# Graph attention on one core: q and k of two batches per product, four wide moves per batch, another order at the end

### What is the reference?

```python
q = _heads(seq_inputs @ Wq + bq)          # 6 heads of 64
k = _heads(seq_inputs @ Wk + bk)
v = _heads(seq_inputs @ Wv + bv)
scores = jnp.einsum('bhqd,bhkd->bhqk', q, k) / np.sqrt(HEAD_SIZE)
bias = jnp.where(graph_mask, 0.0, NEG)[:, None]
probs = jax.nn.softmax(scores + bias, axis=-1)
ctx = jnp.einsum('bhqk,bhkd->bhqd', probs, v)
...
return ctx @ Wf + bf
...
x = _layernorm(x + _L0_gnn_ref(...), axis=-1)
```

### What does the change do?

q and k of batches 2m-1 and 2m are made together. A unit is one of q or k for one chunk, 512 columns, and a pair of batches has six. An odd slot makes the first three units of a pair and the even slot after it the other three; the first slot makes all six of batches 1 and 2, and batch 31 is done alone in two late slots. x is loaded and split two slots earlier. ScalarE's outputs and the low parts are 512 wide over a pair. The blocks lie in another order, so that four DMAs of 384 KB do what sixteen of 96 KB did; for it the transposes read every fourth column of the probabilities. The weights as loaded share their memory with the second `blocks` and `y`, there is one mask in place of two, and the loop is written out. At the end the contexts of batch 30 come ahead of all six turned heads, and the low parts of the context of batch 29 are made earlier.

```diff
+        def qk_place(i, h, n):
+            m, b = pair_of(n)
+            return UNITS * (2 * h + b if m % 2 == 0 else 2 * b + h) + i
+        def units_of(s):
+            if s == 0:
+                return [(0, 1), (1, 1)]
+            return [(0, (s + 3) // 2) if s % 2 else (1, (s + 2) // 2)] if s < B - 3 else []
...
                 for i in range(QUADS):
-                    for r in range(QUADS):
-                        sp.dma_start(to[r * BLOCK:(r + 1) * BLOCK, :, i].rearrange("p k h j b -> p k (h j b)"),
-                                     blocks[par][i * BLOCK:(i + 1) * BLOCK, :, r].rearrange("p k h j b -> p k (h j b)")
-                                     ).then_inc(moved[par], 16)
+                    sp.dma_start(to[:, :, i].rearrange("p k h j b -> p k (h j b)"),
+                                 blocks[par][i * BLOCK:(i + 1) * BLOCK].rearrange("p r k h j b -> p (r k) (h j b)")
+                                 ).then_inc(moved[par], 16)
...
+            def project_unit(s, h, m, i):
+                pe.wait_ge(masked[QK_HEAD[i]], s + 1)
...
+                unit = UNITS * h + i
+                kind, cols = "qk"[unit % 2], slice(unit // 2 * P, (unit // 2 + 1) * P)
+                hi, lo = xT_hi[m % 2], xT_lo[m % 2]
+                product3(qk_bank(i, s)[:],
+                         lambda c: (w_hi[kind][:, c, cols], hi[:, c]),
+                         lambda c: (w_lo[kind][:, c, cols], hi[:, c]),
+                         lambda c: (w_hi[kind][:, c, cols], lo[:, c])).then_inc(qk_mm[i], 1)
...
             def scores(s, c, par):
-                wait(pe, qk_done[c], s + 1)
+                if s in (0, B - 1):
+                    pe.wait_ge(qk_done[c], 1 if s == 0 else B)
+                else:
+                    for unit in (2 * c, 2 * c + 1):
+                        pe.wait_ge(qk_done[unit % UNITS], qk_count(unit // UNITS, pair_of(s)[0]))
...
 (TensorE, end)
-                pe.wait_ge(ident_in, 16)
-                for h in range(3):
-                    turn_head(h, 2 + h)
                 pe.wait_ge(moved[1 - n % 2], moves(n - 1, 1 - n % 2))
...
-                for h in range(3, HEADS):
-                    turn_head(h, (5, 2, 3)[h - 3])
+                pe.wait_ge(ident_in, 16)
+                for h in range(HEADS):
+                    turn_head(h, TURN_HEAD[h])
...
 (VectorE)
-                t = dve.transpose(blocks[par][:, :, :, h].rearrange("p k r j b -> p j (k r) b"),
-                                  probs[:, h].rearrange("p j (m a) -> p j m a", a=BLOCK))
+                t = dve.transpose(blocks[par][:, :, :, h].rearrange("p r k j b -> p j k r b"),
+                                  probs[:, h].rearrange("p j (k a r) -> p j k r a", k=J, a=BLOCK))
...
 (VectorE, end)
+                ctx_low(n - 2, 0)
                 mask_scores(B, 0, par)
+                ctx_low(n - 2, 1)
                 mask_scores(B, 1, par)
-                ctx_low(n - 2, 0)
                 mask_scores(B, 2, par)
                 invert(n, 0)
-                ctx_low(n - 2, 1)
...
 (GpSimd)
+            def unit_low(h, m, i):
+                pool.wait_ge(qk_hi_done[i], qk_count(h, m))
+                at = unit_places(i, h, m)
+                pool.tensor_tensor(qk_lo[:, at], staged(i), qk_hi[:, at].bitcast(F32), ALU.subtract
+                                   ).then_inc(qk_done[i], 1)
```

More of the change, by code:

```diff
@@ L27 @@
 WARMING = 19
+TURN_HEAD = (2, 3, 4, 5, 2, 3)
 QK_HEAD = (4, 5, 2)
-LOOP = (4, 28)
+UNITS = 3
 PARTS = [(kind, slice(c * P, (c + 1) * P)) for c in range(C) for kind in "qk"]
@@ L53, in sems @@
             return [sem(f"{name}{i}") for i in range(n)]
-        w_raw = {k: sb(f"w{k}_raw", [P, C, H]) for k in "qkvf"}
+        opened = sb("opened", [P, 4 * C * H])
+        w_raw = {k: opened[:, i * C * H:(i + 1) * C * H].rearrange("p (c n) -> p c n", c=C)
+                 for i, k in enumerate("qkvf")}
         w_hi = {k: sb(f"w{k}_hi", [P, C, H], F32R) for k in "qkvf"}
@@ L64, in build @@
         xT_raw = pair("xT_raw", [P, C, T])
-        xT_hi = pair("xT_hi", [P, C, T], F32R)
-        xT_lo = pair("xT_lo", [P, C, T], F32R)
+        xT_hi = pair("xT_hi", [P, C, 2, T], F32R)
+        xT_lo = pair("xT_lo", [P, C, 2, T], F32R)
         resid = pair("resid", [P, J, H])
         adj_in = pair("adj_in", [P, J, T], U8)
-        mask = pair("mask", [P, J, T])
-        qk = sb("qk", [P, C, 2, T])
-        qk_hi, qk_lo = sb("qk_hi", [P, C, 2, T], F32R), sb("qk_lo", [P, C, 2, T], F32R)
+        mask = sb("mask", [P, J, T])
+        qk = sb("qk", [P, UNITS, 2 * T])
+        qk_hi = sb("qk_hi", [P, 4 * UNITS, T], F32R)
+        qk_lo = sb("qk_lo", [P, 4 * UNITS, T], F32R)
         v = pair("v", [P, J, H])
@@ L79, in build @@
         inv = sb("inv", [P, HEADS, J])
-        blocks = pair("blocks", [P, J, QUADS, HEADS, J, BLOCK])
+        BLOCKS = J * HEADS * T
+        blocks = [sb("blocks0", [P, QUADS, J, HEADS, J, BLOCK]), opened[:, 0:BLOCKS].rearrange(
+            "p (r k h j b) -> p r k h j b", k=J, r=QUADS, h=HEADS, j=J)]
         probsT = sb("probsT", [P, J, QUADS, HEADS, J, BLOCK])
-        moved_late = blocks[1]
+        moved_late = blocks[1][:].rearrange("p r k h j b -> p (r k h j b)").rearrange(
+            "p (k i h j b) -> p k i h j b", k=J, i=QUADS, h=HEADS, j=J)
         turned = probsT[:].rearrange("p k i h j b -> p (k i h j b)").rearrange("p (h k j t) -> p h k j t", h=HEADS, k=J, j=J)
@@ L91, in build @@
         ctx_lo = sb("ctx_lo", [P, C, T], F32R)
-        late_hi, late_lo = qk_hi[:, :, 0, :], qk_lo[:, :, 0, :]
-        y = pair("y", [P, J, H])
+        late_hi, late_lo = qk_hi[:, UNITS:2 * UNITS], qk_lo[:, UNITS:2 * UNITS]
+        y = [opened[:, BLOCKS + i * J * H:BLOCKS + (i + 1) * J * H].rearrange("p (j d) -> p j d", j=J)
+             for i in range(2)]
         stats = sb("stats", [P, J, 6])
@@ L149, in score_bank, with qk_bank, pair_of, x_of @@
             return bank_s[h if par == 0 else 4 - h + 2 * (h % 2)]
-        def qk_bank(c, par):
-            return score_bank(QK_HEAD[c], 1 - par)
+        def qk_bank(i, s):
+            return score_bank(QK_HEAD[i], s % 2)
+        def pair_of(n):
+            return (n + 1) // 2, (n + 1) % 2
+        def x_of(pieces, n):
+            m, b = pair_of(n)
+            return pieces[m % 2][:, :, b]
+        def qk_place(i, h, n):
+            m, b = pair_of(n)
+            return UNITS * (2 * h + b if m % 2 == 0 else 2 * b + h) + i
+        def unit_places(i, h, m):
+            a, b = qk_place(i, h, 2 * m - 1), qk_place(i, h, 2 * m)
+            return slice(a, b + 1, b - a)
+        def qk_count(h, m):
+            return 2 * m + h
+        def units_of(s):
+            if s == 0:
+                return [(0, 1), (1, 1)]
+            return [(0, (s + 3) // 2) if s % 2 else (1, (s + 2) // 2)] if s < B - 3 else []
+        def chunks_of(s):
+            return {B - 3: (0,), B - 2: (1, 2)}.get(s, ())
+        def counted(s, i):
+            return 1 if s < 0 else min(s + 3, B - 1 + (s == B - 2 or i in chunks_of(s)))
+        def chunk_places(c, n):
+            a, b = [qk_place((2 * c + e) % UNITS, (2 * c + e) // UNITS, n) for e in range(2)]
+            return slice(a, b + 1, b - a)
+        def staged(i):
+            return qk[:, i].rearrange("p (u t) -> p u t", t=T)
         def v_place(n, j, par):
@@ L173, in moves, with run @@
         def moves(n, par):
-            return n * (8 * QUADS * QUADS) + 8 * QUADS * QUADS * (2 - par)
+            return n * (8 * QUADS) + 8 * QUADS * (2 - par)
         def has(n):
             return not isinstance(n, int) or 0 <= n < B
[L180 to L186, removed]
+        def run(slot):
+            for s in range(B - 1):
                 slot(s, s % 2, s + 1)
@@ L194, in load_xT @@
             def load_xT(n, par):
-                wait(sp, x_lo_done, n - 1, apart=True)
+                wait(sp, x_lo_done, n - 1)
                 sp.dma_start(xT_raw[par][:], xT[bass.ds(n, 1)].rearrange("b p c t -> p (b c) t")
@@ L236, in move_blocks @@
                 for i in range(QUADS):
-                    for r in range(QUADS):
-                        sp.dma_start(to[r * BLOCK:(r + 1) * BLOCK, :, i].rearrange("p k h j b -> p k (h j b)"),
-                                     blocks[par][i * BLOCK:(i + 1) * BLOCK, :, r].rearrange("p k h j b -> p k (h j b)")
-                                     ).then_inc(moved[par], 16)
+                    sp.dma_start(to[:, :, i].rearrange("p k h j b -> p k (h j b)"),
+                                 blocks[par][i * BLOCK:(i + 1) * BLOCK].rearrange("p r k h j b -> p (r k) (h j b)")
+                                 ).then_inc(moved[par], 16)
             def slot(s, par, after):
-                if has(s + 3):
-                    load_xT(s + 3, 1 - par)
+                if has(s + 5) and s > 0:
+                    load_xT(s + 5, 1 - par)
                 if has(s + 2):
@@ L264, in _ @@
             load_adj(0, 0)
+            load_xT(2, 0)
```

(165 more changed lines are left out.)

26 lines of the change are left out of this document (13 added, 13 removed).

### What did one profiled run look like?

One profiled execution on the slowest core, in us unless ns is written; L12 is line 12 of the kernel. 1 busy time (PEld: TensorE's weight loads), 2 busy tenths in 40 slices (PEclk: granted clock), 3 DMA queues, 4 the chain that ended last, 5 costly groups with the idle time before them and its releaser, 6 DMA issues.

```text
span 588.9 us, 15282 instructions
## 1 busy us (share of the span) xinstructions
PE 581.1 (99%) x4843; PEld 535.4 (91%) x4843; DVE 463.3 (79%) x1605; ACT 424.5 (72%) x1263; POOL 474.2 (81%) x421
## 2 busy tenths in 40 slices
PE   8999999999999999999999999999999999999996
PEld 8999999999999999999999999999999999999975
DVE  5769777788777797777797777887777987777976
ACT  5887786677786677776677866777866777766782
POOL 0889888888788987888878888887889878888773
PEclk9999999999999999999999999999999999999999
DMA  8256466666565665556665555665666756565672
GB/s 265 69 134 165 109 167 159 160 178 145 148 159 159 159 179 138 154 158 159 165 153 152 158 158 158 177 146 148 160 158 160 182 135 154 153 167 140 165 185 82
DMA packets 69976, 91.56 MB, mean 155 GB/s; under 512 B 10305, under 2 KB 65857, under 8 KB 69953
## 3 DMA queue, kind: packets, MB, share of 16 engines
q1 hardware_dynamic: 69952, 91.27, 58.9%
HBM read 29.89 MB, written 12.58 MB: 72 GB/s over the span
## 4 chain that ended last, share of the span: by engine, by line
PE 97%; DVE 1%; DMA 1%; issue 0%; SPq 0%; POOLq 0%; POOL 0%; ACT 0%; DVEq 0%
PE bank_s L294 53%; PE bank_c L294 16%; PE bank_c L355 14%; PE bank_s L338 13%; DMA wk_raw<-wk_dram 1%; PE bank_s L434 0%; PE bank_c L441 0%; PE bank_s L441 0%; DVE probs L639 0%; DVE ctx_lo L651 0%; POOLq L39 0%; DVE stats L675 0%; DVE wk_lo L623 0%; DVE y L670 0%; POOL rstd L831 0%
## 5 line engine op out<-in xcount | busy, mean ns | idle before, releaser
L824 POOL TENSOR_TENSOR probs<-probs,inv 128x512 f32<-128x512 f32 x192 | 198.2, 1042 | 88.8 <-DVE inv L646 85.8
L639 DVE CUSTOM_DVE_ANT_0 probs<-bank_s,mask 128x256 f32<-128x256 f32 x384 | 141.3, 418 | 97.4 <-PE bank_s L338 97.4
L495 ACT ACTIVATE probs<-probs,least 128x256 f32<-128x256 f32 x384 | 190.7, 515 | 1.4 <-DVE least L639 1.3
L837 POOL TENSOR_TENSOR qk_lo<-qk,qk_hi 128x512 fp32r<-128x512 f32 x93 | 123.2, 1350 | 1.7 <-ACT qk_hi L521 1.7
L659 DVE STREAM_TRANSPOSE blocks<-probs 128x512 f32<-128x512 f32 x186 | 124.5, 692 | 0.0
L512 ACT ACTIVATE qk<-bank_s,bcol 128x256 f32<-128x256 f32 x96 | 45.7, 476 | 104.0 <-PE bank_s L294 104.0
L355 PE MATMUL bank_c<-probsT,v 128*64 128x256 f32 x720 | 84.3, 383 | 0.0
L294 PE MATMUL bank_s<-xT_hi,wk_hi 128*128 128x256 f32 x288 | 80.5, 279 | 0.3 <-DVE wk_lo L623 0.3
L294 PE MATMUL bank_s<-xT_lo,wk_hi 128*128 128x256 f32 x288 | 80.5, 280 | 0.0
L294 PE MATMUL bank_s<-xT_hi,wk_lo 128*128 128x256 f32 x288 | 80.4, 279 | 0.0
L294 PE MATMUL bank_s<-xT_lo,wq_hi 128*128 128x256 f32 x288 | 80.3, 280 | 0.0
(11 more groups left out here) (88 smaller groups left out, 1443.4 us busy)
## 6 DMA issues: line engine op xcount, KB each, us to landing
probsT<-blocks SPq DMA_DIRECT2D x480, 96.0 KB, 2.1
xT_raw<-xT_dram SPq DMA_DIRECT2D x32, 384.0 KB, 3.2
resid<-x_dram SPq DMA_DIRECT2D x32, 384.0 KB, 4.7
out_dram<-y SPq DMA_DIRECT2D x31, 384.0 KB, 5.1
adj_in<-adj_dram SPq DMA_DIRECT2D x32, 64.0 KB, 2.8
blocks<-blocks SPq DMA_DIRECT2D x16, 96.0 KB, 2.1
wq_raw<-wq_dram SPq DMA_DIRECT2D x3, 192.0 KB, 4.6
wk_raw<-wk_dram SPq DMA_DIRECT2D x3, 192.0 KB, 4.7
```

What stands on the lines that cost most here:

```text
L495: e = act.activation(probs[:, h, j, :], probs[:, h, j, :], ACT.Exp, bias=least[:, h, j:j + 1], scale=-1.0, accum_out=total[:, h, j:j + 1])
L639: m = dve.tensor_tensor_reduce(probs[:, h, j, :], score_bank(h, par)[:, j * T:(j + 1) * T], mask[par][:, j, :], -SCALE, LEAST_START, ALU.a ...
L824: pool.tensor_tensor(probs[:, h], probs[:, h], inv[:, h, :].unsqueeze(2).to_broadcast((P, J, T)), ALU.mult).then_inc(probs_done[h], 1)
L837: pool.tensor_tensor(qk_lo[:, c], qk[:, c], qk_hi[:, c].bitcast(F32), ALU.subtract).then_inc(qk_done[c], 1)
```

### What were the times without the change?

| | |
|---|---|
| Measured, median of 3 | 590.78 us |
| The profiled execution | 591.12 us, span 588.9 us, granted clock 0.998 |
| Busy TensorE, weight loads | 581.1 us (99%), 535.4 us (91%) |
| Busy VectorE, ScalarE, GpSimd | 463.3 us (79%), 424.5 us (72%), 474.2 us (81%) |
| Chain that ended last | TensorE 97%, VectorE 1%, DMA 1% |

### Faster or slower?

Slower: a run takes 4.1% more time than it did.

The changed kernel takes 615.02 us (median of six, 612.84 to 617.9) against 590.87 us before: a ratio of 1.0411, 95% interval 1.0383 to 1.0439. It is slower by 24 us, outside the range of the prediction.

A forecast was written before the change was run, and what follows sets the result against it. The prediction took TensorE to bound the kernel wherever the change acts. From 590.8 us it subtracted 5.0 for the wide products and 1.1 for the end, giving 584.7 us, range 582.3 to 588.0.

The forecast's parts named there:

- The wide products: Products of q and k: 810 pairs of 256 columns become 512-column ones, 229 ns against 235.2, 5.0 us less.
- TensorE bounds the kernel wherever the change acts: Steady state: TensorE's stages follow each other without a wait, so the 5.0 us saved all lie on the path.
- The forecast's rival: Transposes 0.4 us longer make GpSimd's low parts of q and k late for scores: about 596 us; chance of slower 0.13.
- The longer opening slot moves work and adds none: Opening slot: its additional work is only moved there, so the sum holds no cost for it.
- The end, forecast at 1.1 us less: After the last blocks: a TensorE wait mostly gone, contexts of batch 30 starting at about 567; 1.1 us less in all.
- The wait of 1.11 us for the low part of a context: At the end TensorE idles 1.11 us; this should mostly go, as VectorE makes that part before masking scores.
- the turned heads: At the end, six heads placed after the contexts of batch 30 were to wait for GpSimd's divisions; no separate size.

### Why was the prediction wrong?

**The wide products.** The forecast put a product of 512 columns at 229 ns, by a straight line through two narrower ones. It came out at 229 ns, and with the transposes reading neighbouring columns again a slot is 17.72 us against 17.87. This step held; it is worth 0.15 us in each of 28 slots, about 4 us, where 5.0 were forecast.

**"TensorE bounds the kernel wherever the change acts": the step that failed most.** The forecast knew that the transposes would read every fourth element and named what 0.4 us more for each would do, but gave that little chance, and the sum held no term for it. They went from 0.69 to 1.09 us, 2.4 us a slot for six. That is less than the 3.6 us which VectorE had to spare; by this sum alone TensorE would have stayed in front. But it pushes the mask and the normalising of the slot into the time of GpSimd's low parts of q and k, where they take 1.1 and 2.7 us in place of 0.4 and 1.85. Together VectorE needs 18.1 us of a slot of 18.3, TensorE has to wait, and the chain of work that ended last is 76% VectorE. The main cause of the slowdown is thus the transposes' read of every fourth column: with the plain read (neighbouring columns) put back in the changed kernel and nothing else, the time falls from 615.0 to 591.9 us; the read of every fourth column alone, in the kernel before, costs 17.4 us, 590.7 to 608.1; and with the strided read kept but GpSimd's low parts cut to one column, the slot is 17.71 us again. Of the 23.0 us between the profiled executions with the strided and the plain read, by the starts of the mask, 16.7 lie in 26 slots, 0.64 each, and 4.4 in the last two. The forecast's rival had the 0.4 us and an overfull VectorE right, but priced them by low parts that come late for the scores, about 596 us. Among TensorE's listed waits in the changed kernel 8.4 us are for VectorE's masking of scores and none for a low part of q or k, so that mechanism was another, and 596 was too low by 19 us.

The Trainium skill, SBUF — State Buffer, in the section on the DMA port swizzle, says that SBUF has lines of 16 bytes and that an access which goes on to a new line pays for it. The read here moves 16 bytes from element to element, and the trace agrees, 0.69 to 1.09 us. The same note counts a stride of four float32 as free; here it was not, and the measurement decides. The same page, in the section on who interferes with whom, says that a copy or tensor_scalar of VectorE in a mode of two ports and an operation of GpSimd block each other for a whole instruction, and the trace agrees in the effect: the mask took 0.38 us ahead of the low parts and 1.1 us among them. In which mode the mask and the normalising run, no run here shows.

**"The longer opening slot moves work and adds none."** It adds. The first slot does two batches of q and k, and with the plain read the fourth batch after the first begins its scores 6.8 us later than in the kernel before (86.29 against 79.46). Of these 6.0 are the products of that slot, 54 of 512 columns in place of 54 of 256; 0.6 are a later start of this execution, as the first scores began at 13.50 against 12.92. The 25 slots from there gain 3.8 us. The slots of batches 29 and 30 hold 6.35 us less of products, but only 3.0 us come back (28.8 us from the scores of batch 29 to the blocks of batch 30, 31.8 before), since VectorE sets the pace there: from 530.2 us to the blocks the chain is VectorE's. Two runs with the plain read bear it out: 6.35 us of products put there once more left the time at 592.1 us, and less work on VectorE there brought it to 587.9.

**The end, forecast at 1.1 us less.** It is 1.9 us more: from the blocks of batch 30, ready at 558.1 us in the kernel before and with the plain read alike, to the end it takes 32.7 us in place of 30.8. The forecast took four moves to be through at about 567; the last lands at 569.3, 11.2 us after the blocks, while sixteen were issued in 10.19. So the contexts of batch 30 begin only 0.8 us sooner after the blocks (11.3 in place of 12.1). TensorE has moved the heads of the last batch that it turns itself behind these contexts, so it idles 3.28 us ahead of them, and three of these heads, 1.3 us, now come after. Near the end of that idle time the granted clock falls to its lower level, 0.50 (1.2 GHz), and it is 0.66 in the mean over the contexts, which take 4.23 in place of 2.74 us; four of ten executions, at 590.05 to 590.57 us, had a granted clock of 0.999 throughout. The wait of 1.11 us for the low part of a context did go, and the turned heads, forecast to wait for GpSimd's divisions, waited for nothing.

With the plain read the terms add up in the spans of the profiled executions: +6.8 - 3.8 - 3.0 + 1.9 is the 1.9 us between 588.9 and 590.8 (between the medians, 590.7 and 591.9, it is 1.2). The strided read adds the other 23.0 to 613.8.

### What carries over to other kernels?

A new order of data can be paid for by the engine that reads or writes it with a stride, here 0.4 us in each of 186 transposes; price that instruction before counting the transfers it saves. An engine with time to spare is no free room: ask what its later operations will run beside once they slip. Work moved from the end to the opening comes back only as far as the engine that is relieved sets the pace at the end, here 3.0 of 6.35 us.

### What did the runs show that was not expected?

- A transpose of 32 by 32 blocks, 128x512 float32, took 0.69 us reading neighbouring columns and 1.09 us reading every fourth, in five kernels of the first kind and three of the second.
- The normalising of 128x384 took 0.55 us with GpSimd's low parts cut to one column and 1.33 us beside them; the mask 0.44 and 1.09 us.
- Four moves of 384 KB saved half of the issue but little of the whole: 5.9 to 6.0 us to issue and 10.9 to 11.2 us from the first issue to the last landing, against 11.1 and 12.6 us for sixteen of 96 KB in the changed kernel.
- An idle stretch of TensorE of 3.3 us ended at the lower granted clock, 0.50, and the contexts behind it had 0.66 in the mean; without the idle time they ran at 1.00. Idle time alone does not tell it: with GpSimd's low parts cut to one column, 2.55 us of it were followed by 1.00.
